# Two reorderings in a bidirectional Mamba mixer: state 9's C rows on TensorE, state 12's forward decays on ScalarE

**Trace summary.** The page is one execution under the profiler, slowest core; times in us unless marked ns, Lnnn a source line. Parts: engine busy times, 40 slices in busy tenths (PEclk is TensorE's granted clock), DMA queues, the critical chain, the costliest instruction groups (busy, mean ns, idle before and its releaser), DMA issues. The chain is left out here.

```text
span 3373.6 us, 55587 instructions
## 1 busy us (share of the span) xinstructions
PE 2750.7 (82%) x18699; PEld 2112.3 (63%) x18699; DVE 2511.4 (74%) x3291; ACT 2260.7 (67%) x4081; POOL 2148.3 (64%) x1488
## 2 busy tenths in 40 slices
PE   3999999522799996788898888888888888769984
PEld 2455555321699983466666666666666666659984
DVE  3788888534233334699999999999999999977893
ACT  1577777521222224989999998999989989756652
POOL 1223322266233333989999899998989999843564
PEclk9899999755899998989999999999999999889995
DMA  4455555221556555322222222222222222322322
GB/s 104 92 101 104 104 104 101 55 62 52 166 190 195 192 155 181 105 75 78 76 71 83 76 77 83 75 70 83 78 78 80 77 71 82 103 57 68 85 54 69
DMA packets 202031, 321.54 MB, mean 95 GB/s; under 512 B 37434, under 2 KB 108630, under 8 KB 197146
## 3 DMA queue, kind: packets, MB, share of 16 engines
q1 hardware_dynamic: 188530, 299.01, 32.0%
q0 software_dynamic: 12224, 18.29, 1.6%
q10 hardware_dynamic: 1008, 0.72, 0.1%
HBM read 269.84 MB, written 55.68 MB: 96 GB/s over the span
## 5 line engine op out<-in xcount | busy, mean ns | idle before, releaser
L1636 POOL TENSOR_TENSOR resid_x<-s_ux,s_B_rows 128x1024 f32<-128x1024 f32 x256 | 605.8, 2367 | 122.4 <-PE s_y L2357 121.3
L2188 DVE TENSOR_TENSOR_SCAN resid_x<-s_dA,resid_x 128x1024 f32<-128x1024 f32 x256 | 582.2, 2274 | 50.9 <-ACT s_dA L1848 49.6
L2196 DVE TENSOR_TENSOR_SCAN resid_x<-s_late,s_back_in 128x1024 f32<-128x1024 f32 x256 | 583.9, 2281 | 5.3 <-PE s_back_in L2344 2.9
L2357 PE MATMUL s_y<-identity,resid_x 128*128 128x128 f32 x4096 | 564.0, 283 | 8.3 <-issue 5.3
L2357 PEld LDWEIGHTS s_y<-identity,resid_x 128*128 128x128 f32 x4096 | 503.4, 147 | 61.3 <-issue 36.0
L1644 POOL TENSOR_TENSOR resid_x<-resid_x,s_C_rows 128x1024 f32<-128x1024 f32 x192 | 454.8, 2369 | 3.6 <-DVE resid_x L2188 3.4
L2203 DVE TENSOR_TENSOR resid_x<-resid_x,s_C 128x1024 f32<-128x1024 f32 x320 | 383.0, 1197 | 31.2 <-PE s_C L2332 31.2
L491 DVE TENSOR_REDUCE a_row_max<-a_maxscores 128x2 f32<-128x512 f32 x512 | 336.0, 685 | 86.0 <-PE a_maxscores L566 85.5
L1848 ACT ACTIVATE s_dA<-s_dt,s_A 128x510 f32<-128x510 f32 x512 | 330.2, 676 | 76.8 <-DVE resid_x L2188 75.6
L2344 PE MATMUL s_back_in<-identity,resid_x 128*128 128x128 f32 x2048 | 297.5, 292 | 99.4 <-ACT resid_x L1869 50.7
L1858 ACT ACTIVATE s_late<-s_dt,s_A 128x510 f32<-128x510 f32 x512 | 338.2, 710 | 0.8 <-DVE resid_x L2196 0.8
(11 more groups left out here) (449 smaller groups left out, 5588.9 us busy)
## 6 DMA issues: line engine op xcount, KB each, us to landing
s_B_rows<-forward_rows SPq DMA_DIRECT2D x256, 256.0 KB, 3.3
e_w<-L_ffn_w_by_expert SPq DMA_DIRECT2D x71, 768.0 KB, 4.6
s_C_rows<-forward_rows SPq DMA_DIRECT2D x192, 256.0 KB, 3.3
a_Q<-split_qk SPq DMA_DIRECT2D x96, 192.0 KB
split_qk<-a_parts SPq DMA_DIRECT2D x32, 384.0 KB, 2.7
e_x<-slot_inputs SPq DMA_DIRECT2D x71, 130.0 KB
a_K<-split_qk SPq DMA_DIRECT2D x64, 128.0 KB
s_late<-choice_outputs SPq DMA_DIRECT2D x16, 512.0 KB, 5.4
```

What stands on the lines that cost most here:

```text
L1636: tt(R[s, 0], ux[par][:], brow[s % BRING][:].unsqueeze(1).broadcast_to([P, C2, W]), ALU.mult).then_inc(S["in_ready"], 1)
L2188: nc.vector.tensor_tensor_scan(r, a, r, 0.0, ALU.mult, ALU.add).then_inc(S["scanned"], 1)
L2196: nc.vector.tensor_tensor_scan(r[:, ::-1], a[:, ::-1], b[:, ::-1], 0.0, ALU.mult, ALU.add).then_inc(S["scanned"], 1)
L2357: last = mm(YP[:, t, c2 * P:(c2 + 1) * P], R[s, d][:, c2, t * P:(t + 1) * P], core.ident[:], is_transpose=True, start=((s, d) == (0, 1) an ...
```

**Old kernel.**

| | before |
|---|---|
| median of three runs | 3375.64 us (3373.69 to 3388.64) |
| profiled execution, its own time | 3375.44 us |
| its span | 3373.6 us |
| granted TensorE clock, mean | 0.912 |
| PE busy | 2750.7 us (82%) |
| DVE busy | 2511.4 us (74%) |
| ACT busy | 2260.7 us (67%) |
| POOL busy | 2148.3 us (64%) |

**Computes.**

```python
def _mamba(x, in_w, conv_w, conv_b, xproj_w, dt_w, dt_b, A_log, D, out_w):
    xz = jnp.einsum('ble,ie->bli', x, in_w)
    xc, z = jnp.split(xz, 2, axis=-1)
    ...
    xt = jax.lax.conv_general_dilated(xt, conv_w[:, None, :], (1,), [(DC - 1, 0)], feature_group_count=DI)
    xc = _silu(jnp.transpose(xt, (0, 2, 1)) + conv_b)
    x_dbl = jnp.einsum('bld,rd->blr', xc, xproj_w)
    dt, Bm, Cm = jnp.split(x_dbl, [DTR, DTR + DS], axis=-1)      # DS = 16 states
    dt = jax.nn.softplus(jnp.einsum('blr,dr->bld', dt, dt_w) + dt_b)
    A = -jnp.exp(A_log)
    dA = jnp.exp(dt[..., None] * A)
    dBx = dt[..., None] * Bm[:, :, None, :] * xc[..., None]
    def step(h, inp):
        dA_t, dBx_t, C_t = inp
        h = dA_t * h + dBx_t
        y = jnp.einsum('bds,bs->bd', h, C_t)
        return (h, y)
    ...
    y = y * _silu(z)
    return jnp.einsum('bld,ed->ble', y, out_w)

out_f = _mamba(out, ...)                  # forward
out_b = _mamba(out[:, ::-1], ...)[:, ::-1]   # backward
```

**Change tried.** In each engine's program the order of two pieces of work is swapped. On TensorE the C rows for state 9's forward weighing, so far the first work of chunk 18, are issued at the end of chunk 17's own work, ahead of the convolution that follows that chunk. On ScalarE, in chunk 22 (state 11, `SHUT`), the forward decays of state 12 are issued before the eviction of the last convolution. All waits and operations stay as they are.

```diff
+ROWS_AHEAD = (18,)
 ACT_NEXT = {18: [("conv", 0, 1)], 20: [("conv", 1, 0)]}
 ACT_BETWEEN = {15: (0, ("bc",)), 17: (1, ("conv", 0, 0)), 22: (1, ("conv", 1, 1))}
...
                             if s == SHUT and live(i, 1):
                                 back_decays(i - 1, (u + 1) % 2, s + 1)
-                            if c in ACT_BETWEEN:
+                            if c in ACT_BETWEEN and s != SHUT:
                                 between(i, u, c)
                             if s + 1 < DS and live(i, 1):
                                 decays(i - 1, (u + 1) % 2, s + 1)
                             if s + 1 == DS and live(i, 0):
                                 decays(i, u, 0)
+                            if c in ACT_BETWEEN and s == SHUT:
+                                between(i, u, c)
...
-                            if live(i, 1):
+                            if live(i, 1) and c not in ROWS_AHEAD:
                                 c_rows(i - 1, (u + 1) % 2, s, 0 if s in OWN else 1)
...
+                        if c + 1 in ROWS_AHEAD and live(i, 1):
+                            c_rows(i - 1, (u + 1) % 2, s + 1, 0 if s + 1 in OWN else 1)
                         if live(i, 0):
                             for what in PE_AT.get(c, ()):
                                 prep(i, u, what)
```

**Effect.**

| | before | with both edits |
|---|---|---|
| median of 20 runs each | 3378.99 us (3371.55 to 3395.97) | 3359.61 us (3354.00 to 3379.49) |
| profiled execution, its own time | 3375.44 us | 3362.94 us |
| its span | 3373.6 us | 3361.0 us |
| granted TensorE clock, mean | 0.912 | 0.909 |

What follows compares the result with a forecast made beforehand. VectorE was taken to set the mixer's pace, with waits for ScalarE's decays and TensorE's C rows. 14 rounds x 1.3 us = 18 us gave 3357 us, range 3350 to 3368 us.

Steps and rivals of the forecast that it cites:

- the stated chances: Whole kernel: 0.57 faster by over 0.5%, 0.38 within 0.5%, 0.05 slower by over 0.5%.
- 14 equal rounds: Mixer rounds holding the next step's convolutions: 1.3 us gained in each of 14, 18 us in all.
- The C rows' wait goes and comes back: State 9's weighings: 2.03 us wait goes, about 1.5 us returns at the second, 0.5 us ends at the ScalarE wait.
- State 12's scan 2.2 us earlier: VectorE: decays moved into ScalarE's gap end near 2068.4, so the scan that waited 2.17 us starts about 2.2 us earlier.
- Only the chain's part passes state 13: State 13's scan: of 2.2 us gained only 1.3 us pass, the duration of the decays that left.
- The chain is the limit: ScalarE: SiLUs and table loads behind the eviction set state 13's decays and its scan, starting 1.3 us earlier.
- The way to a slower time: Before state 13: longer TensorE idle costs granted clock, backward inputs over 2 us later a round, about 3392 us.

**Why the prediction was right.**

The prediction named 3357 us, within 3350 to 3368; the median was 3359.61. The kernel before had a higher median in the 20 runs beside it (3378.99) than the 3375.64 the prediction started from, so the reduction itself, 19 us by the medians and 17 by the ratio, is what to hold against the forecast 18. The likelier side by the stated chances was a gain of over 0.5%; by the ratio it is 0.49%, and its interval, 0.33 to 0.65%, lies on both sides of that line.

**Main cause.** ScalarE in the mixer paces VectorE once a round: the last convolution's eviction, an activation table load, three SiLUs, a table load and then state 13's decays run in one chain, and VectorE's scan of state 13 waits for its end. Before, state 12's decays stood between the eviction and the first load. Moved ahead, into a gap in which ScalarE waited for TensorE, they left the chain. The length of a round, in those rounds that repeat closely, fell from 99.96 to 98.76 us. With that move alone the round took 98.78 us; with the C rows' move alone 99.95 us. Over the 14 rounds with convolutions 1.2 us make 16.8 us.

**How well 14 equal rounds describe the gain: partly luck.** From the mixer's first forward scan to state 13's scan in the last of the 14 rounds the time fell by 16.65 us (1397.74 to 1381.09), but not in equal parts. From state 13's scan in the first round to that in the second it fell by 3.24 us (101.33 to 98.09): in the kernel before VectorE had four small waits there, of 0.33 to 0.48 us, three of them for C rows. They are gone with both edits and with the decays moved alone; why was not tried. Across the four turns of the rolled loop (two rounds to a turn) the longer rounds fell by 2.3 us in all instead of 4.8, for their extra time varies. The two differences nearly cancel.

**The C rows' wait goes and comes back: right.** The forecast was that 1.5 of 2.03 us would return at state 9's second weighing, because TensorE works back to back and only its order changed. It returned as 1.55 us. The remaining 0.5 us was to end at the wait for state 12's decays; with the C rows moved alone that wait grew from 2.17 to 2.64 us, and the time did not change beyond its interval (ratio 0.9984, 0.9961 to 1.0006).

**State 12's scan 2.2 us earlier: right.** In the round read, state 9's backward scan, which stands ahead of both changes, starts at 2051.89 us before and at 2044.71 us after, 7.18 us apart. The last convolution's eviction starts 7.19 us apart (2068.68 and 2061.49), so it stayed where TensorE puts it, as forecast. On that base state 12's scan starts at 2068.30 us instead of 2070.59, 2.29 us earlier, where 2.2 was forecast.

**Only the chain's part passes state 13: right in kind, 0.1 us too large in size.** State 13's scan comes 1.21 us earlier (2069.08 us after, 2076.26 on the same base, for 2077.47), where 1.3 was forecast from the decays' duration of 1.29 us. The distance from the eviction's start to the table load's start is what counts: 1.90 us before (2068.68 to 2070.58) and 0.70 us after (2061.49 to 2062.19), so 1.20 us was saved. Of the decays' 1.31 us from start to start, 0.1 is given back because the next activation starts 0.59 us after the eviction's start, within its 0.69 us, while the load waits for its end. By the Trainium skill's "ScalarE: Activation LUTs" (section "What ACT_TABLE_LOAD costs") back-to-back activations overlap by about 93 ns, and the trace agrees with 0.10 us. Over 14 rounds the term is 16.8 us and not 18.2.

**The chain is the limit: right, and tested.** With both edits and the gate's SiLU over 128 of its 1024 columns, 0.75 us shorter, the round fell by 0.74 us. With two matmuls fewer in the last convolution, so that its eviction came earlier, the round fell by 0.48 us. With all three SiLUs over 128 columns the round fell by 2.2 us, of which the wait at state 13 accounts for 1.6 and small waits behind it for 0.6.

**The way to a slower time did not come.** TensorE's idle time before state 13's backward inputs did grow, from 3.65 to 4.74 us, but the eight transposes behind it took 1.97 us in both kernels, and VectorE waited 0.20 us for them in both. The granted clock during them was 0.50, the lower level of 1.2 GHz, in both, and it was back at 1.00 by 5.0 us behind their start before and by 3.4 us after: the longer idle time cost no clock here.

**The profiled spans** differ by 12.6 us only. The first forward scan of the mixer came 3.28 us later after the change (1387.04 for 1383.76), from stages that it does not touch. From there the time fell by the 16.65 us above, and the rest behind it grew by 0.77 us.

**What to carry to other kernels.**

When a wait of the pacing engine is taken away by reordering another engine that is itself back to back, look for the next thing asked of that engine: here it took back 1.55 of 2.03 us, and the next wait the rest. What paid was to move work out of an in-order chain that ends last and into a gap in which the same engine waits for somebody else. It was worth the 1.20 us, start to start, by which the chain shrank, and not what went of the wait at state 12's scan, which fell from 2.17 to 0.36 us. "Perfetto Trace Analysis" of the Trainium skill (section "Optimization Strategy") advises finding the gaps of the limiting engine and what blocks it. Both waits are such gaps in this trace, and here the same had to be asked of the next gap before a gain was booked.

**What the runs showed of the hardware.**

A switch of the activation table cost 1.3 us on ScalarE: the load at 2062.19 took 1.28 us, came directly behind the eviction, and the first SiLU began 1.30 us after the load's start. "ScalarE: Activation LUTs" (section "What ACT_TABLE_LOAD costs") of the Trainium skill gives about 1283 ns for the load, with which the trace agrees, and another 1380 ns or so for a drain. No such time appears at either load in this chain: the second one, at 2066.46, likewise began directly behind the SiLU before it, and the decays behind it began 1.29 us after its start. The measurement decides here, 1.3 us a switch.

The mixer's rounds 4 to 13 are a rolled loop with two rounds in its body. Every second round there was longer, by 0.9 to 3.5 us, four times in each profile, as often as this loop turns back; with all SiLUs over 128 columns a fifth round of the loop was longer too, by 1.3 us. Of the written-out rounds only the second was, by 1.4 us, and only where state 12's decays had not been moved. At the loop's turns TensorE with both edits, in the midst of its stream, starts the sums in a round's first chunk, those of the last state of the piece before, 1.66 to 2.19 us late, though the profile shows nothing that it waited for, and VectorE's multiplication with the gate follows 1.27 to 3.17 us late. From TensorE and VectorE with both edits:

```profile
2091.94 1.09 PE L2360 MATMUL s_y<-identity,resid_x 128*128 128x128 f32 x8 [1.66 <-issue]
```

```profile
2094.22 1.22 DVE L2226 TENSOR_TENSOR s_late<-s_y,s_z 128x1024 f32<-128x1024 f32 x1 [1.27 <-issue]
```

That the turn of the loop is the cause was not tried. Such extra time varies between profiles of one kernel, which is why the quiet rounds, and not whole times, carried the comparisons here.
